# Another place for the projection matmuls within a double step of attention

### What is the reference?

```python
def reference(x, ...):                       # x: (4, 2048, 2048)
    x = x + attn(layernorm(x))
    x = x + ffn(layernorm(x))

def attn(x):
    q = (x @ Wq + bq) -> (B, 32, S, 64)
    k = (x @ Wk + bk) -> (B, 8, S, 64), repeated 4 times
    v = (x @ Wv + bv) -> (B, 8, S, 64), repeated 4 times
    attn = softmax(q k^T / sqrt(64))
    return (attn @ v) @ Wo + bo

def ffn(h):                                   # int32 weights, 0 to 255
    Wg, Wu, Wd = (w - 128) * scale[:, None]
    return (silu(h @ Wg^T) * (h @ Wu^T)) @ Wd^T
```

### What does the change do?

The projection matmuls of a double step are issued ahead of its contexts, and no longer behind its sums. In the double step in which a tile begins, they stand between the contexts and the sums. What is computed, the number of matmuls in each double step and the programs of all other engines stay as they are.

```diff
+            def fill(k):
+                f, c0, c1 = FILL_AT[k]
+                kind, t = FILL[f]
+                if c0 == 0 < c1:
+                    fill_bank_free(f)
+                if c1 > c0 and kind == "Q":
+                    queries(t, FILL_BANK, c0, c1)
+                elif c1 > c0:
+                    project(t, c0, c1)
+
             for k in range(258):
                 for n in (2 * k, 2 * k + 1):
                     if n < 512:
                         scores(n)
                 if k == 0:
                     queries(2, half(PS_D, 0), 0, 16)
                     queries(3, half(PS_D, 1), 0, 16)
+                begins = k in FILL_AT and FILL_AT[k][1] == 0
+                if k in FILL_AT and not begins:
+                    fill(k)
                 for n in ctx_steps(k):
                     context(n)
+                if begins:
+                    fill(k)
                 for n in sum_steps(k):
                     softmax_sums(n)
-                if k in FILL_AT:
-                    f, c0, c1 = FILL_AT[k]
-                    kind, t = FILL[f]
-                    if c0 == 0 < c1:
-                        fill_bank_free(f)
-                    if c1 > c0 and kind == "Q":
-                        queries(t, FILL_BANK, c0, c1)
-                    elif c1 > c0:
-                        project(t, c0, c1)
```

### What did one profiled run look like?

One profiled execution on the slowest core, in us unless ns is written; L12 is line 12 of the kernel. 1 busy time (PEld: TensorE's weight loads), 2 busy tenths in 40 slices (PEclk: granted clock), 3 DMA queues, 4 the chain that ended last, 5 costly groups with the idle time before them and its releaser, 6 DMA issues.

```text
span 1984.4 us, 40193 instructions; the slowest of 8 cores (1980.2 to 1984.4 us)
## 1 busy us (share of the span) xinstructions
PE 1905.3 (96%) x14224; PEld 916.7 (46%) x14224; DVE 1269.1 (64%) x2081; ACT 1098.5 (55%) x1243; POOL 170.5 (9%) x265
## 2 busy tenths in 40 slices
PE   5999899999999999999999999999999999999998
PEld 3544455555555555444444444444444444444443
DVE  5623566666667667666666666666666565778668
ACT  2425798998888963544444444444444362526250
POOL 2001111110001100010000000000001000001010
PEclk9999999999999999999999999999999999999999
DMA  9627633342136337788888777767778687668967
GB/s 232 199 43 126 115 75 74 69 92 44 45 65 105 100 109 203 156 149 151 152 153 155 140 139 131 128 128 128 130 132 131 138 299 237 186 224 254 280 203 228
DMA packets 83184, 290.29 MB, mean 146 GB/s; under 512 B 11056, under 2 KB 11056, under 8 KB 69040
## 3 DMA queue, kind: packets, MB, share of 16 engines
q0 software_dynamic: 22080, 148.91, 43.5%
q1 hardware_dynamic: 60912, 138.81, 21.3%
HBM read 394.64 MB, written 60.82 MB: 230 GB/s over the span
## 4 chain that ended last, share of the span: by engine, by line
PE 89%; DVE 4%; DMA 3%; issue 2%; ACT 0%; DVEq 0%; ACTq 0%; POOLq 0%; SPq 0%
PE PS_C L746 14%; PE PS_B L746 14%; PE PS_A L746 11%; PE PS_D L602 6%; PE PS_B L838 5%; PE PS_C L838 5%; PE PS_D L544 5%; PE PS_D L838 4%; PE PS_A L838 4%; PE PS_D L634 3%; PE PS_D L614 3%; PE PS_B L535 3%; PE PS_A L522 3%; DMA arena<-wq 2%; PE PS_B L583 2%
## 5 line engine op out<-in xcount | busy, mean ns | idle before, releaser
L746 PE MATMUL PS_B<-arena 128*128 128x512 bf16 x1280 | 303.8, 380 | 0.3 <-DVE arena L1228 0.3
L746 PE MATMUL PS_C<-arena 128*128 128x512 bf16 x1280 | 291.9, 379 | 0.0
L992 ACT ACTIVATE arena<-arena 128x1024 bf16<-128x1024 bf16 x160 | 161.2, 1051 | 206.3 <-PE PS_C L838 98.1
L919 ACT ACTIVATE arena<-arena 128x1024 bf16<-128x1024 bf16 x256 | 254.8, 1047 | 0.0
L746 PE MATMUL PS_A<-arena 128*128 128x512 bf16 x1024 | 232.1, 379 | 0.8 <-DVE arena L1258 0.8
L1185 DVE TENSOR_TENSOR arena<-arena 128x1024 bf16<-128x1024 bf16 x320 | 215.7, 683 | 2.1 <-ACT arena L919 2.1
L746 PEld LDWEIGHTS PS_B<-arena 128*128 128x128 bf16 x1280 | 125.5, 98 | 152.0 <-issue 1.8
L746 PEld LDWEIGHTS PS_C<-arena 128*128 128x128 bf16 x1280 | 125.2, 98 | 151.0
L905 ACT ACTIVATE arena<-PS_B 128x1024 bf16<-128x1024 f32 x171 | 174.8, 1022 | 28.3 <-PE PS_B L583 26.7
L905 ACT ACTIVATE arena<-PS_A 128x1024 bf16<-128x1024 f32 x171 | 174.8, 1022 | 27.7 <-PE PS_A L583 26.1
L905 ACT ACTIVATE arena<-PS_C 128x1024 bf16<-128x1024 f32 x170 | 173.7, 1022 | 22.4 <-PE PS_C L583 20.7
(11 more groups left out here) (136 smaller groups left out, 2323.1 us busy)
## 6 DMA issues: line engine op xcount, KB each, us to landing
arena<-dws SPq DMA_DIRECT2D x288, 256.0 KB, 5.0
arena<-gwt POOLq DMA_DIRECT2D x32, 1024.0 KB, 10.0
arena<-uwt POOLq DMA_DIRECT2D x32, 1024.0 KB, 9.8
dws<-dwt POOLq DMA_DIRECT2D x64, 512.0 KB, 12.1
arena<-xt SPq DMA_DIRECT2D x16, 1024.0 KB, 12.8
arena<-wq POOLq DMA_DIRECT2D x32, 512.0 KB, 6.5
arena<-wo POOLq DMA_DIRECT2D x6, 2048.0 KB, 23.5
arena<-xt SPq DMA_DIRECT2D x32, 256.0 KB, 5.2
```

The source lines that it names most:

```text
L746: m = e.matmul(BK(bank), w[:, c * P:(c + 1) * P], factor_x(j, c), start=(first and c == 0), stop=(c == 7), skip_group_check=not first)
L919: e.activation(v, v, AF.Copy, bias=-128.0, scale=1.0).then_inc(a_cen, 1)
L992: e.activation(dst, RG(ring_of(g, qt)), AF.Copy, bias=c, scale=1.0).then_inc(a_dcen, 1)
```

### How fast was the old version?

| | |
|---|---|
| median of 3 runs | 1990.84 us (1988.88 to 2116.61) |
| profiled execution | 1985.97 us, span 1984.4 us |
| cores in that execution | 1980.2 to 1984.4 us |
| TensorE matmul busy | 1905.3 us, 96% |
| VectorE busy | 1269.1 us, 64% |
| ScalarE busy | 1098.5 us, 55% |
| chain that ended last | TensorE 89%, VectorE 4%, DMA 3%, issue 2% |

### What happened to the run time?

Change in run time: +0.92%.

The changed kernel took 2006.65 us (median of 5 runs, 2006.11 to 2011.53) against 1990.84 us: a ratio of 1.0092, 95% interval 1.0076 to 1.0108. It is slower by 0.9%, and the time lies above the range that was forecast. Some executions of these kernels ran at a lower clock on one or both dies and took 4 to 18% longer; the ratios and the medians of the experiments leave them out. The profiled execution has a span of 2005.8 us. Nearly all of the difference arises in attention: from the first scores to the last it takes 573.46 us in the profiled core (174.30 to 747.76), and took 555.20 us before (172.05 to 727.25), 18.3 of the 21.4 us between the spans. Behind it the work is the same.

The account below looks back on a forecast made before the run. The prediction took TensorE to bound attention, with ScalarE close behind. Some 12 us saved by fewer turns of shape, less 5 us of added waits, gave about 7 us less: 1983 us, between 1974 and 1993.

Parts of the forecast that it names:

- TensorE sets the pace of this stage: Attention, 340 to 500 us: TensorE busy 151.26 of 160 us, ScalarE 143.27, so gains count only down to about 90%.
- A turn of shape less in each double step with sums, some 12 us off the path: TensorE in attention: three full shape turns and a cheap one replace four, saving 0.1 us in each of about 125 steps.
- The wait vanishes where a tile ends in a step with sums and no context copy; seven waits of 0.9 us gone: Where projection tiles begin: more distance from a tile's end to the next begin removes seven TensorE waits on VectorE's eviction.
- Some eighteen waits longer by 0.4 to 0.8 us: Tile begins with the context copy and reciprocal ahead of the eviction on VectorE: less time after the sums, longer TensorE waits.
- the 5 forecast: TensorE's waits at projection tile begins: seven gone and some eighteen longer, 5 us more in all.

### Why was the prediction wrong?

The main cause: the projections in front of the contexts end their tile earlier, before VectorE has worked off the division of the last contexts, which stands ahead of the tile's eviction in its queue. TensorE therefore waits longer where the next tile begins, and in all 43.2 us on VectorE in place of 21.9; its granted clock, 1.00 before between 230 and 620 us, falls to 0.95 to 0.98. When no division was put into the last two double steps of a tile, with the same order on TensorE, the kernel took 1973.37 us.

- **"TensorE sets the pace of this stage": right.** In both kernels no scores wait for ScalarE's exponentials, and what TensorE saves or loses shows in the total.
- **"A turn of shape less in each double step with sums, some 12 us off the path": right.** A double step of the same content went from 2.21 to 2.08 us. With the divisions moved in the same way in both orders, and waits of 19.9 us in both, the changed order is 14.6 us faster (1973.37 against 1987.96 us). The Trainium skill, "TensorEngine Tiling (Array Packing)", section Key Properties, says that a change of tiling mode drains TensorE. The traces agree with a price: 0.13 us in that double step.
- **"The wait vanishes where a tile ends in a step with sums and no context copy; seven waits of 0.9 us gone": this is the step that failed.** It gave the eviction a start at the tile's end and counted only TensorE's work up to the next begin. But the reciprocal (1.75 us) and two multiplies of the last division were still ahead of it. They had been ahead of it before, too; a later end of the tile had been hiding them. At one such place the eviction waited 0.55 us for the tile before the change, and for the multiplies after it; TensorE's wait went from 0.84 to 2.42 us. None of these waits vanished: at the six such places with the largest waits on VectorE, they were 4.3 us together and became 12.2 us, 7.9 us more in place of some 6 less. With the divisions kept out of the tile's last two double steps they are 0.2 us together, so the distance would have been long enough for an eviction that starts at the tile's end.
- **GpSimd was left out.** The end of a tile also releases GpSimd, whose addition of 1.28 us runs while VectorE multiplies. Before the change it met the two multiplies behind the eviction and cost nothing; after it, the two ahead. With the addition cut to 8 columns these two took 0.86 us instead of 2.34, four waits of 2.4 to 2.8 us fell to 0.94 us or less, and the kernel took 1996.04 us.
- **"Some eighteen waits longer by 0.4 to 0.8 us", where a tile begins ahead of the sums: right in the sum, which is at the low end, but unevenly spread.** Five of them grew by 1.0 to 1.3 us, the others by 0.2 us at most. With these begins put back behind the sums the waits fell by 7.0 us, from 43.2 to 36.2.
- **The contexts' own waits were in no term.** They went from 1.4 to 8.0 us. Where a tile ends in a double step with a context copy, its last projections used to stand between the sums and the next contexts, which need that copy; now only scores stand there.
- **The clock was in no term.** The granted clock of the profiled core lacks 12.3 us of full clock between 230 and 620 us, and none before. Eight projections behind a wait of 2.42 us took 1.70 us in place of 1.05. Nine waits on VectorE are now 2.0 to 2.8 us long, and the longest before was 1.3 us; the clock did not fall behind every one of them.

The sum by these terms: 21.3 us of waits in place of the 5 forecast, less 14.6 us of turns, plus 12.3 us of clock are 19.0 us. Measured are 2006.65 less 1990.84, that is 15.8 us, or by the ratio of the runs 0.92%, 18 us. The term of the clock is an estimate from rounded shares of the slowest core; no run changed the clock and left the waits alone, so how much each wait cost through the clock stays open.

Half of the change was undone in one more run: with the beginning projections back behind the sums the kernel took 1998.08 us. So both halves lose, about 8.6 us by where a tile begins and the rest by where it goes on and ends.

### What carries over to other kernels?

When work of the pacing engine is moved earlier, look at what the end of that work releases, and at where the released instruction stands in the other engine's queue; the distance to the next use is worth nothing while something else is ahead of it. A change of order can hold a real saving (14.6 us here) under a larger wait that it makes; the same edit of the other engine's queue on both orders, one run each, separates the two. Here that edit was worth nothing to the old order and 33 us to the new one.

### What did the runs show of the hardware?

A VectorE multiply of 32x256 elements with both inputs in SBUF, 0.43 us by itself, took 1.90 us while GpSimd added 128x512 in 1.28 us. The multiply ends at 341.15 us, 0.29 us behind the end of the addition (339.58 + 1.28 = 340.86 us). This is its row in the changed kernel's timeline of VectorE, from a stretch that begins at 340 us, inside this second multiply:

```profile
339.25 1.90 DVE L1107 TENSOR_TENSOR arena<-arena 32x256 bf16<-32x256 f32 x1
```

The Trainium skill, "SBUF — State Buffer", section Who interferes with whom, says that a VectorE instruction with two SBUF inputs contends with a GpSimd instruction that reads SBUF, and that the later one is blocked, not slowed. The length agrees. Which of the two comes first does not show: by its record the multiply began at 339.25 us, ahead of the addition at 339.58 us, and yet it was the one that was held.

The granted clock fell behind waits of 2.0 to 2.8 us in several places, though not behind all of them, as between 340 and 350 us (busy times by stretch, changed kernel):

```profile
340.00:350.00 10.00, 7.58 (x84) 3.82 (x86) 5.56 (x8) 5.83 (x7) 0.86 (x1) 0.83 0.47 105
350.00:360.00 10.00, 8.68 (x128) 4.95 (x126) 6.85 (x11) 8.36 (x9) 0.57 (x1) 1.00 0.33 56
```

0.83 is a mean of the two levels, 2.4 and 1.2 GHz: TensorE had idled 2.42 us, was at the lower level for a part of the stretch, and was at full speed again in the next.
